# State-space rows: one convolution at the end of the row before, scaled rows made inside the chunks, scaled values one chunk ahead

### What is the reference?

```python
# h: (4, 512, 256); one batch row of 512 positions is a "row" of the kernel
zxbcdt = _rmsnorm(hidden_states, ln1_w) @ W_in
z, xv, Bv, Cv, dt = jnp.split(zxbcdt, splits, axis=-1)
xBC = jnp.concatenate([xv, Bv, Cv], axis=-1)          # 512 features, 4 tiles of 128
xp = jnp.pad(xBC, ((0, 0), (3, 0), (0, 0)))
xBC = silu(sum((xp[:, k:k + l, :] * conv_w[k] for k in range(4))) + conv_b)
...
dt = jax.nn.softplus(dt + dt_bias)
dA = dt * a
y = _ssd(xh * dt[..., None], dA, Bh, Ch, 128)         # 4 chunks of 128 positions a row
y = y + D[None, None, :, None] * xh
y = _rmsnorm(y * silu(z), norm_w)
h = res + y @ W_out
return h + silu(_rmsnorm(h, ln2_w) @ w1) * (_rmsnorm(h, ln2_w) @ w3) @ w2
```

### Which lines change?

The convolution of feature tile 1 of the next row is made at the end of a row, ahead of `low(b, 1, ...)`. VectorE and ScalarE run the fill steps c1 and c2 after the convolutions (the silus) of tiles 2 and 3, and c3 right behind them. The rows `xh` and the next row's front rows are no longer made ahead of the chunks but in chunks 1 and 2. The values `xd` and `t0` of a chunk are made one chunk ahead, into two buffers each.

```diff
-        xd, t0 = sb("xd", [P, 2, P]), sb("t0", [P, 2, P])
+        xd, t0 = sb("xd", [P, 2, 2, P]), sb("t0", [P, 2, 2, P])
...
                     for f in range(NF):          # ScalarE
                         act.wait_ge(conv, 4 * (NF * b + f + 1))
                         act.activation(xc[:, f, :], ca[:, f % 2, :], ACT.Silu, bias=conv_b[:, f:f + 1]).then_inc(conv_out, 1)
-                        if f > 0:
-                            fill(f"c{f}")
+                        if f > 1:
+                            fill(f"c{f - 1}")
+                    fill("c3")
...
+                def skipped_rows(r):             # VectorE
+                    dve.wait_ge(cur_ready, r + 1)
+                    for t in range(TB):
+                        ins = dve.tensor_scalar(xh[:, t:t + 1, :], X[:, bass.ds(TB * r + t, 1), :], cur[:, 0, t:t + 1],
+                                                cur[:, 1, t:t + 1], ALU.subtract, ALU.mult)
+                    ins.then_inc(xh_ready, 1)
+
+                def values(b, c):
+
+                    if c < TB - 1:
+                        for h in range(2):
+                            dve.tensor_scalar(xd[:, c % 2, h, :], xtm[:, c, :], dec[:, c, h:h + 1], None, ALU.mult)
+                    for h in range(2):
+                        ins = dve.tensor_scalar(t0[:, c % 2, h, :], xtm[:, c, :], heads[:, 2, h:h + 1], None, ALU.mult)
+                    ins.then_inc(xd_done, 1)
...
-                    for f in range(1, NF):
+                    if first:
+                        convolution(0, 1)
+                        proj.factors(dve, 1)
+                        dve.wait_ge(proj.stat, 24)
+                    for f in range(2, NF):
                         convolution(b, f)
-                        if first and f == 1:
-                            proj.factors(dve, 1)
-                            dve.wait_ge(proj.stat, 24)
-                        fill(f"c{f}")
-                    dve.wait_ge(cur_ready, b + 1)
-                    for t in range(TB):
-                        ins = dve.tensor_scalar(xh[:, t:t + 1, :], X[:, bass.ds(TB * b + t, 1), :], cur[:, 0, t:t + 1],
-                                                cur[:, 1, t:t + 1], ALU.subtract, ALU.mult)
-                    ins.then_inc(xh_ready, 1)
+                        fill(f"c{f - 1}")
+                    fill("c3")
                     dve.wait_ge(dt_act, 4 * b + 4)
...
-                    if not last:
-                        dve.wait_ge(xh_ready, b + 1)
-                        current(b + 1)
-                        front_scale(b + 1, hx)
                     fill("tm")
+                    values(b, 0)
                     dve.wait_ge(ee_done, b + 1)
                     for c in range(TB):
                         q = TB * b + c
                         dve.wait_ge(y_done, AHEAD + q)
-                        for h in range(2):
-                            dve.tensor_scalar(xd[:, h, :], xtm[:, c, :], dec[:, c, h:h + 1], None, ALU.mult)
-                            ins = dve.tensor_scalar(t0[:, h, :], xtm[:, c, :], heads[:, 2, h:h + 1], None, ALU.mult)
-                        ins.then_inc(xd_done, 1)
...
                         fill(c)
+                        if c < TB - 1:
+                            values(b, c + 1)
+                        if c == 1:
+                            skipped_rows(b)
+                        if c == 2 and not last:
+                            dve.wait_ge(xh_ready, b + 1)
+                            current(b + 1)
+                            front_scale(b + 1, hx)
                         dve.wait_ge(y_done, AHEAD + q + 1)
...
                     normalize(1, xh)
                     if not last:
                         step_decay(b + 1)
+                        convolution(b + 1, 1)
                     low(b, 1, ft_l, ft_h)
...
-                            pe.matmul(ps[:, bank_f[1], 0:2 * P], btm[:, c, :], xd[:, :, :], start=True,
+                            pe.matmul(ps[:, bank_f[1], 0:2 * P], btm[:, c, :], xd[:, c % 2, :, :], start=True,
```

More of the change, by code:

```diff
@@ L2241, in row @@
                                 ins = dve.scalar_tensor_tensor(y1[:, h, :], t_banks(c % 2)[:, P * (2 + h):P * (3 + h)],
-                                                               ecs[:, c, h:h + 1], t0[:, h, :], ALU.mult, ALU.add)
+                                                               ecs[:, c, h:h + 1], t0[:, c % 2, h, :], ALU.mult, ALU.add)
                             ins.then_inc(ys, 1)
@@ L2247, in row @@
                         else:
-                            dve.tensor_tensor(flat(y2), yd, flat(t0), ALU.add).then_inc(ys, 1)
+                            dve.tensor_tensor(flat(y2), yd, flat(t0[:, 0, :, :]), ALU.add).then_inc(ys, 1)
                             dve.wait_ge(ys, 7 * b + 1)
```

### What does the profiler show before the change?

One profiled execution on the slowest core, in us unless ns is written; L12 is line 12 of the kernel. 1 busy time (PEld: TensorE's weight loads), 2 busy tenths in 40 slices (PEclk: granted clock), 3 DMA queues, 4 the chain that ended last, 5 costly groups with the idle time before them and its releaser, 6 DMA issues. The chain is left out here.

```text
span 1004.2 us, 17568 instructions
## 1 busy us (share of the span) xinstructions
PE 864.8 (86%) x6580; PEld 702.9 (70%) x6580; DVE 627.8 (63%) x1540; ACT 444.6 (44%) x971; POOL 243.0 (24%) x319
## 2 busy tenths in 40 slices
PE   6678988988999789999675978978978798899995
PEld 5444444444544579999564968978978698799994
DVE  4778967866884455354598576675665544554455
ACT  2446766766777344243242442542442232443331
POOL 3014714832982023232110000100100000233220
PEclk9799999999999999999877899999999799999998
DMA  9700820850684261392260000000000002923815
GB/s 270 238 1 12 298 94 21 302 211 1 251 302 198 98 257 48 120 333 96 78 267 0 2 1 1 2 0 0 0 1 1 1 2 74 417 86 122 295 43 179
DMA packets 46493, 118.49 MB, mean 118 GB/s; under 512 B 5892, under 2 KB 28572, under 8 KB 42064
## 3 DMA queue, kind: packets, MB, share of 16 engines
q1 hardware_dynamic: 43344, 109.44, 30.3%
q0 software_dynamic: 3072, 8.03, 2.2%
HBM read 69.96 MB, written 47.87 MB: 117 GB/s over the span
## 5 line engine op out<-in xcount | busy, mean ns | idle before, releaser
L683 DVE TENSOR_REDUCE attn_nm<-banks 128x2 f32<-128x1024 f32 x128 | 154.1, 1218 | 34.1 <-PE banks L875 33.6
L539 ACT ACTIVATE attn_pt<-banks 128x512 f32<-128x512 f32 x256 | 139.6, 597 | 30.6 <-PE banks L897 27.6
L897 PE MATMUL banks<-attn_qp,attn_kp 64*128 64x512 f32 x256 | 103.4, 470 | 6.2 <-ACT attn_pt L539 5.4
L875 PE MATMUL banks<-attn_kp,attn_qp 64*128 64x512 f32 x256 | 89.6, 468 | 9.7 <-DVE attn_nm L683 6.8
L1192 ACT ACTIVATE moe_sil<-banks 128x256 f32<-128x256 f32 (+1 forms) x96 | 36.6, 382 | 135.7 <-PE banks L67 135.0
L65 PE MATMUL banks<-ssm_ft_hi,ssm_w_hi 128*128 128x256 f32 x256 | 77.2, 301 | 17.9 <-DVE ssm_work L1884 17.6
L912 PE MATMUL banks<-attn_pt,attn_v 128*32 128x256 f32 x1024 | 82.4, 397 | 6.8 <-ACT attn_ot L528 6.8
L1202 DVE TENSOR_TENSOR moe_hid<-moe_sil,banks 128x256 f32<-128x256 f32 (+1 forms) x96 | 40.1, 419 | 65.2 <-ACT moe_sil L1192 64.5
L1973 POOL TENSOR_TENSOR ssm_rq<-ssm_ms,proj_nhalf 128x4 f32<-128x4 f32 x8 | 11.7, 1460 | 268.7 <-DVE ssm_ms L2254 268.7
L897 PEld LDWEIGHTS banks<-attn_qp,attn_kp 64*128 64x128 f32 x256 | 42.7, 187 | 47.1 <-ACT attn_pt L539 25.2
L66 PE MATMUL banks<-ssm_ft_lo,ssm_w_hi 128*128 128x256 f32 x256 | 73.4, 287 | 0.0
(11 more groups left out here) (334 smaller groups left out, 2567.2 us busy)
## 6 DMA issues: line engine op xcount, KB each, us to landing
moe_expert_hi<-split_experts SPq DMA_DIRECT2D x14, 704.0 KB, 6.7
moe_expert_lo<-split_experts SPq DMA_DIRECT2D x14, 704.0 KB, 8.0
attn_raw<-in_wexp SPq DMA_DIRECT2D x18, 544.0 KB, 4.8
split_experts<-split_first_hi SPq DMA_DIRECT2D x5, 1088.0 KB, 6.5
split_experts<-split_first_lo SPq DMA_DIRECT2D x5, 1088.0 KB, 8.6
moe_expert_hi<-split_experts SPq DMA_DIRECT2D x14, 384.0 KB, 8.2
moe_expert_lo<-split_experts SPq DMA_DIRECT2D x14, 384.0 KB, 9.7
split_experts<-split_second_hi SPq DMA_DIRECT2D x4, 1088.0 KB, 6.6
```

The costliest lines, as they stand in the source:

```text
L539: act.activation(pt[:, T % 3, a, :], ps_sc[:, a % 2, :], ACT.Exp, scale=HD ** -0.5).then_inc(exp_done, 1)
L683: dve.tensor_reduce(nm[:, qt, 2 * i:2 * i + 2], ps_ring[:, ring.slot(name), :, :], AX_X, ALU.max, negate=True).then_inc(emptied["dve"], 1)
L875: ins = pe.matmul(o[:, half, :], qp[rows, i, at:at + P], kp[rows, i // 2, :], start=True, stop=True)
L897: pe.matmul(ps_sc[:, a % 2, :], kp[rows, g, P * kt:P * (kt + 1)], qp[rows, 2 * g + a // 2, :], start=True, stop=True).then_inc(sc_filled, 1)
```

### What were the times without the change?

| | |
|---|---|
| median of 3 executions | 1003.57 us (1003.29 to 1009.33) |
| profiled execution, its own time | 1006.05 us |
| its span in the profile | 1004.2 us |
| TensorE matmul busy | 864.8 us (86%) |
| VectorE busy | 627.8 us (63%) |
| ScalarE busy | 444.6 us (44%) |
| TensorE busy from 652 to 730 us (row 2) | 68.64 us of 78 |
| TensorE busy from 730 to 806 us (row 3) | 60.71 us of 76 |
| TensorE busy from 806 to 850 us (feed-forward part of row 3 alone) | 41.08 us of 44 |

### What was expected?

TensorE was taken as the fullest engine in the state-space rows, stopping for VectorE. A row gives 3.3 - 0.6 + 2.4 = 5.1 us, three rows with fill about 15 us: 988.5 us, range 983 to 995 us.

### Did it help?

The kernel needs nearly the same time, 0.41% less.

The changed kernel takes 998.54 us (median of 20 executions, 993.86 to 1005.68); the kernel before took 1002.61 us in as many. The ratio is 0.9959, with a 95% interval of 0.9941 to 0.9977: about 4 us less, where 15 were forecast. The profiled execution of after has a span of 992.3 us (994.07 us, near the lowest of its 20), and that of before 1004.2 us (1006.05, longer than 19 of its 20), so that the two traces are 12 us apart where the medians are 4. A row starts here with VectorE's copy of the sums (`ssm_csum`), and its back holds two norms (each starts with `ssm_ms`). Of these 12 us 7.6 lie between the first copy of the sums (row 0) and the second norm of row 3; the rest is in stages that the change doesn't touch.

What follows compares the result with a forecast made beforehand.

Steps and rivals of the forecast that it cites:

- rows and values: Chunks and front: values a chunk ahead remove TensorE's 2.4 us wait; scaled rows (1.38 us) leave the front, hidden in chunks.
- Row 0: Row without fill: given nothing; a late convolution at its end may cost 1.5 us, which the values ahead give back.
- the sum for the waits for products: TensorE's feed-forward fill, row 2: of 5.9 us waiting, 2.6 stays and 3.3 goes, against 0.6 for a third silu.
- one silu more ahead of the first product: Front of a row: ScalarE does a third silu of 512 columns before VectorE's first product, costing about 0.6 us.
- the longest wait of before, 2.6 us: TensorE's fill: wait for the product behind the first convolution, expected to stay, since nothing ahead of it gets shorter.
- the convolution that leaves the front: Front of a row: one convolution less on VectorE, 0.48 us and 2.32 us, counted towards the waits that go.
- what was moved to the end of a row: End of a row: the convolution's 2.8 us just fits VectorE's 2.80 us of idle time ahead of the low part.

### Why was the prediction wrong?

The whole change took 998.54 us, where 988.5 was forecast with a range of 983 to 995. It is a sum of a gain of some 17 us and a loss of some 13, and the prediction priced the loss at 0.6 us a row. The loss comes from taking one convolution out of a row's front and putting the feed-forward fill steps behind the next convolution: that saved nothing in the front, made the first feed-forward product of a row 3.0 us late, and lowered TensorE's clock.

**Right: rows and values.** Values made a chunk ahead should take away TensorE's wait of 2.4 us a row, and the scaled rows should leave the front and hide in chunks 1 and 2. The wait fell to 0.2 us, and the rows hid. With only these two moves the kernel took 985.6 us against 1002.6, a gain of 17 us and so more than the 15 forecast for everything. In row 2 it is 5.8 us: 1.8 up to the first `mm`, 2.9 in the chunks, 1.1 between the two norms, where the clock was 1.00 instead of 0.89. Row 0, which the prediction gave nothing, gives 2.3 us (56.2 to 53.9), all of it between its two norms, where the clock was 0.99 instead of 0.81. The size of the gain was so in part luck: the prediction had nothing to say of the clock.

**Wrong, the main cause: what stands ahead of the first product.** The step that failed is the sum for the waits for products: of 5.9 us a row 3.3 were to go and 0.6 to come back, for one silu more ahead of the first product. In row 2 they fell by 0.8 us, to 5.1: of the 3.3 us only 0.7 are left, but where 2.6 + 0.6 = 3.2 us were to remain for the first products of the row, 4.4 were measured. The change puts the first product behind the convolution of tile 2, and this one writes the buffer that the silu of tile 0 still reads; it waited 4.13 us for ScalarE, which had first an exp of 1.06 us, a table load of 1.28 and two silus of z to do. The first product came at 11.6 us after the start of the row instead of 8.6, and the second as much later. With a third convolution buffer the first came at 9.2 us, and the kernel took 989.5 us instead of 998.5: the buffer wait is 2.4 us a row, the silu the 0.6 that was forecast. No other single edit to the changed kernel gave so much back; the next was worth 6.0 us. The prediction also took the longest wait of before, 2.6 us, as that for the product behind the first convolution; the trace has TensorE going on at 665.64 us, behind the second product (665.16 to 665.58), and no wait for the first. So the first product's delay opened a wait of 3.09 us where there had been none.

**Wrong: the convolution that leaves the front.** Its 2.8 us were counted into what goes. But VectorE was idle for ScalarE right behind it, so the idle time just grew, from 2.26 to 5.01 us, with the first product in its old place. The work had been in idle time already. Moved alone, with nothing else changed, it made the kernel 4.0 us slower (1006.6 against 1002.6). Added to the moves of rows and values, with the fill steps in their old places, it made it some 8 us slower (992.7 against 984.9 on one chip, 994.4 against 985.6 on two).

**Missed: TensorE's clock.** A longer wait was priced at its length. In row 2, behind 3 us of idling, the granted clock was at 0.50, that is 1.2 GHz, for nine microseconds, and up-projections 2 to 4 ran in it. With throwaway transposes in the gaps the clock stayed at 1.00, and from the second product to the first `mm` it took 8.35 us instead of 10.43; the kernel took 992.6 us instead of 998.5. How far the clock falls behind such a gap differs from one execution to the next. Two executions of the changed kernel had their first products at the same places and waits of 3.09 and 3.10 us in row 1, and in slices of 3 us from 9 us after the copy one had clocks of 0.84, 0.59, 1.00 and 1.00, the other 0.86, 0.50, 0.50 and 0.50. Row 1 took 75.4 us in the one and 78.2 in the other, at mean clocks of 0.95 and 0.91. Of the changed kernel's 20 executions those of 1004.8 and 1005.7 us had a mean clock of 0.925, those under 995 us 0.934 to 0.940. The Trainium skill, "TensorE: Matmul & The Clock Gate", Part 1, says that the array is throttled by default and activity releases it, with a window that runs free, so that one kernel can have another number of slow matmuls from run to run. The two executions agree with that.

**Right as to the idle time, not as to the cost: what was moved to the end of a row.** The convolution just fits the 2.8 us there, and the back of row 2, from the first norm on, took 24.5 us before and after. But with only rows and values moved it took 23.4 us, at a higher clock between the norms. In row 0, where no fill hides the convolution, the second norm and the next copy of the sums are 7.9 us apart instead of 6.8: 1.1 us, for a forecast of up to 1.5.

The balance: the moves of rows and values give 17 us. Of the loss, the convolution's place takes 4 us when it alone is changed and 8 on top of the moves of rows and values. The fill steps' place takes 10.6 us on top of the convolution's where rows and values stay as before (1017.2 against 1006.6), and 3 to 6 where rows and values are moved too (997.1 against 994.4 on one chip, which is not clear of the noise; 998.5 against 992.7 on two; the first of each pair is the whole change, the second the same with the fill steps alone put back). The terms depend on each other, and how much of that is the clock was not separated.

**Open:** why the convolution's place costs 4 to 8 us, when the first product stays where it was. The 1.1 us at the end of row 0 is shown. A further part is a lower clock in the back of rows 1 and 2: between the two norms of row 1 the same 100 matmuls took 14.6 us at 1.00 in all three traces with the convolution in its old place, and 15.6 to 17.3 us at 0.89 to 0.80 in all eight with it at the end of the row before. So the place and the lower clock go together; by which gap of TensorE the one brings on the other was not tried.

### What carries over to other kernels?

Before counting work taken out of a chain as a gain, see what the engine waits for right behind it: here the 2.8 us convolution lay ahead of a wait for another engine, and its removal turned into 2.8 us more of waiting. When an operation moves up in an order, list what it needs at its new place, buffers to be freed above all, and not only what it needed at the old one. A change of several parts is worth taking apart: here moving rows and values gave 17 us, and moving the convolution and the fill steps took 13 of them back.

### What did the runs show of the hardware?

A gap on TensorE cost more than its length: in row 2 a wait of 3.09 us left the array at 1.2 GHz for three slices of 3 us, worth a further 2.1 us, and 46 throwaway transposes in each of three rows more than paid for themselves (992.6 against 998.5 us). The same wait in row 1 left it there for three slices in one execution and for less than two in another.

The table load between the exp and the silu took 1.28 us. The Trainium skill, "ScalarE: Activation LUTs", section "What ACT_TABLE_LOAD costs", gives about 1283 ns for it, and about 1380 ns of drain beside it. The load agrees with the trace; the drain isn't to be seen here, since the load starts 0.02 us behind the end of the exp (650.17 + 1.06 to 651.25) and the silu 0.02 us behind the load (651.25 + 1.28 to 652.55).
